# Another division of labour and another token layout in the last normalization of a Mamba and mixture-of-experts layer

### Which function is being tuned?

```python
def _layernorm(x, axis=-1, eps=1e-05):
    m = jnp.mean(x, axis=axis, keepdims=True)
    v = jnp.var(x, axis=axis, keepdims=True)
    return (x - m) / jnp.sqrt(v + eps)

x = _layernorm(x + mamba(x))                    # a selective scan over 512 x 16 states
x = _layernorm(x + top2_of_8_experts(x))        # the last stage normalizes this sum
return x
```

### What does the change do?

SyncE issues the stores after the loads, instead of ScalarE. The last span of two groups is normalized by VectorE with one subtract-and-multiply each, once GpSimd is done with all spans. The addition of epsilon and the negation of the mean move from VectorE to GpSimd. The views of `expert_out` and of the output are turned, so that partition p holds the tokens 32p to 32p + 31 instead of the tokens p, p + 128, and so on.

```diff
-    y_v = d.y[0:TOKENS, :].rearrange("(i p) n -> p i n", p=P)
-    o_v = d.out.rearrange("(i p) n -> p i n", p=P)
+    y_v = d.y[0:TOKENS, :].rearrange("(p i) n -> p i n", p=P)
+    o_v = d.out.rearrange("(p i) n -> p i n", p=P)
+    LAST = G - SIZES[-1]
     @block.sync
...
             sp.dma_start(o[:, lo:hi], y_v[:, lo:hi]).then_inc(t.arena_loaded[m], 16)
+        for lo, hi in spans:
+            if lo < LAST:
+                sp.wait_ge(o_done, hi)
+            else:
+                sp.wait_ge(last_done, hi - lo)
+            sp.dma_start(o_v[:, lo:hi, :], o[:, lo:hi]).then_inc(out_stored, 16)
+        sp.wait_ge(out_stored, 16 * len(spans))
     @block.vector
...
-            dve.wait_ge(stats_done, 2 * m + 2)
-            nc.vector.tensor_scalar(var[:, lo:hi], mv[:, lo:hi, 1], 4.0 * EPS, None, ALU.add).then_inc(moved, 1)
-            nc.vector.tensor_scalar(minus_mean[:, lo:hi], mv[:, lo:hi, 0], -1.0, None, ALU.mult).then_inc(moved, 1)
+        dve.wait_ge(rstd_done, 2 * len(spans))
+        for g in range(LAST, G):
+            nc.vector.tensor_scalar(o[:, g, :], o[:, g, :], mv[:, g, 0:1], rstd[:, g:g + 1], ALU.subtract, ALU.mult)\
+                .then_inc(last_done, 1)
     @block.gpsimd
     def _(pool):
         for m, (lo, hi) in enumerate(spans):
-            pool.wait_ge(moved, 2 * m + 2)
+            pool.wait_ge(stats_done, 2 * m + 2)
+            nc.gpsimd.tensor_scalar(var[:, lo:hi], mv[:, lo:hi, 1], 4.0 * EPS, None, ALU.add).then_inc(rstd_done, 1)
+            if lo < LAST:
+                nc.gpsimd.tensor_scalar(minus_mean[:, lo:hi], mv[:, lo:hi, 0], -1.0, None, ALU.mult)\
+                    .then_inc(moved, 1)
+            pool.wait_ge(rstd_done, 2 * m + 1)
             nc.gpsimd.tensor_tensor(rstd[:, lo:hi], var[:, lo:hi], t.minus_half[:, 0:hi - lo], ALU.pow)\
                 .then_inc(rstd_done, 1)
-            pool.wait_ge(rstd_done, m + 1)
-            nc.gpsimd.tensor_tensor(shift[:, lo:hi], minus_mean[:, lo:hi], rstd[:, lo:hi], ALU.mult)\
-                .then_inc(shift_done, 1)
+            if lo < LAST:
+                pool.wait_ge(rstd_done, 2 * m + 2)
+                pool.wait_ge(moved, m + 1)
+                nc.gpsimd.tensor_tensor(shift[:, lo:hi], minus_mean[:, lo:hi], rstd[:, lo:hi], ALU.mult)\
+                    .then_inc(shift_done, 1)
     @block.scalar
...
-            act.wait_ge(shift_done, m + 1)
-            for g in range(lo, hi):
-                nc.scalar.activation(o[:, g, :], o[:, g, :], ACT.Identity, bias=shift[:, g:g + 1],
-                                     scale=rstd[:, g:g + 1]).then_inc(o_done, 1)
-            act.wait_ge(o_done, hi)
-            act.dma_start(o_v[:, lo:hi, :], o[:, lo:hi]).then_inc(out_stored, 16)
-        act.wait_ge(out_stored, 16 * len(spans))
+            if lo < LAST:
+                act.wait_ge(shift_done, m + 1)
+                for g in range(lo, hi):
+                    nc.scalar.activation(o[:, g, :], o[:, g, :], ACT.Identity, bias=shift[:, g:g + 1],
+                                         scale=rstd[:, g:g + 1]).then_inc(o_done, 1)
```

More of the change, by code:

```diff
@@ L1882, in combine @@
     o_done = sem("c_o_done")
+    last_done = sem("c_last_done")
     out_stored = sem("c_out_stored")
-    y_v = d.y[0:TOKENS, :].rearrange("(i p) n -> p i n", p=P)
-    o_v = d.out.rearrange("(i p) n -> p i n", p=P)
+    y_v = d.y[0:TOKENS, :].rearrange("(p i) n -> p i n", p=P)
+    o_v = d.out.rearrange("(p i) n -> p i n", p=P)
+    LAST = G - SIZES[-1]
     @block.sync
```

### Where does the old version spend its time?

One profiled execution on the slowest core, in us unless ns is written; L12 is line 12 of the kernel. 1 busy time (PEld: TensorE's weight loads), 2 busy tenths in 40 slices (PEclk: granted clock), 3 DMA queues, 4 the chain that ended last, 5 costly groups with the idle time before them and its releaser, 6 DMA issues. The chain is left out here.

```text
span 1480.8 us, 29011 instructions
## 1 busy us (share of the span) xinstructions
PE 1319.2 (89%) x8844; PEld 1096.6 (74%) x8845; DVE 1096.2 (74%) x1839; ACT 1011.1 (68%) x1370; POOL 1066.9 (72%) x970
## 2 busy tenths in 40 slices
PE   4699899999899899899998996099999999999990
PEld 1367678678678677677787785089999999999980
DVE  5779989879989879889788894556566666656554
ACT  4898997997998998989989872233434343433334
POOL 3379888888988998979989997645555555555543
PEclk8699999999999999999999997599999999999995
DMA  7423132132232232232222336332664732622217
GB/s 266 139 65 100 61 107 74 62 101 70 85 118 71 77 112 76 82 118 70 89 88 76 97 97 221 125 74 40 170 153 102 203 92 40 170 39 43 32 22 231
DMA packets 96433, 150.25 MB, mean 101 GB/s; under 512 B 10867, under 2 KB 51443, under 8 KB 96341
## 3 DMA queue, kind: packets, MB, share of 16 engines
q1 hardware_dynamic: 74372, 116.52, 24.6%
q0 software_dynamic: 16704, 27.29, 9.3%
q10 hardware_dynamic: 5264, 5.26, 1.0%
HBM read 100.26 MB, written 48.78 MB: 101 GB/s over the span
## 5 line engine op out<-in xcount | busy, mean ns | idle before, releaser
L1336 POOL TENSOR_TENSOR arena<-arena 128x1024 f32<-128x1024 f32 x256 | 605.6, 2377 | 25.7 <-DVE arena L1035 14.8
L477 PEld LDWEIGHTS d_ps<-ident,arena 128*128 128x128 f32 x2048 | 240.5, 144 | 148.3 <-issue 70.1
L477 PE MATMUL d_ps<-ident,arena 128*128 128x128 f32 x2048 | 323.0, 282 | 29.5 <-DVE arena L1035 26.2
L1035 DVE TENSOR_TENSOR_SCAN arena<-arena,carry,d_ps 128x512 f32<-128x512 f32 x256 | 313.7, 1267 | 45.0 <-PE d_ps L477 44.8
L1035 DVE TENSOR_TENSOR_SCAN arena<-arena,d_ps 128x512 f32<-128x512 f32 x256 | 300.6, 1208 | 59.6 <-PE d_ps L477 58.2
L770 ACT ACTIVATE arena<-u_tok,b_tok 128x512 f32<-128x512 f32 x508 | 324.7, 712 | 18.1 <-PE d_ps L477 17.3
L490 PE MATMUL y_ps<-ident,arena 128*128 128x128 f32 x2048 | 298.0, 275 | 12.2 <-POOL arena L1336 12.2
L1682 ACT ACTIVATE h_t<-ht_ps 128x512 f32<-128x512 f32 x142 | 84.4, 594 | 288.4 <-PE ht_ps L1737 288.4
L788 ACT ACTIVATE arena<-dt,neg_a 128x2048 f32<-128x2048 f32 x128 | 255.4, 1995 | 2.1 <-DVE neg_a L1265 1.1
L490 PEld LDWEIGHTS y_ps<-ident,arena 128*128 128x128 f32 x2048 | 239.3, 142 | 13.9 <-POOL arena L1336 13.8
L1722 PE MATMUL h_ps<-arena,xg_t 128*128 x852 | 217.6, 404 | 0.6 <-issue 0.6
(11 more groups left out here) (221 smaller groups left out, 1595.1 us busy)
## 6 DMA issues: line engine op xcount, KB each, us to landing
arena<-c_rows SPq DMA_DIRECT2D x128, 256.0 KB, 3.3
arena<-weight_parts SPq DMA_DIRECT2D x20, 1024.0 KB, 6.0
weight_parts<-arena SPq DMA_DIRECT2D x64, 256.0 KB, 3.5
xg<-expert_rows POOLq DMA_DIRECT2D x71, 130.0 KB, 2.4
arena<-in_pieces SPq DMA_DIRECT2D x16, 512.0 KB, 7.6
arena<-in_pieces SPq DMA_DIRECT2D x64, 128.0 KB, 3.3
expert_out<-arena SPq DMA_DIRECT2D x1, 4224.0 KB, 14.9
weight_parts<-arena SPq DMA_DIRECT2D x4, 1024.0 KB, 5.0
```

The source lines that it names most:

```text
L477: last = nc.tensor.matmul(d_ps[:, c % 2, j * P:(j + 1) * P], ub[:, g % U_RING, j, c * P:(c + 1) * P], t.ident[:], start=True, stop=True, i ...
L1035: nc.vector.tensor_tensor_scan(h[:, g % H_RING, c, :], decay[:, g % D_RING, c, :], d_ps[:, c % 2, :], 0.0 if i % 2 == 0 else carry[:, n, c ...
L1336: nc.gpsimd.tensor_tensor(h[:, g % H_RING, lo:hi, :], h[:, g % H_RING, lo:hi, :], c_row[:, g % C_RING:g % C_RING + 1, :].broadcast_to([P, ...
```

### What were the times without the change?

| what | before |
|---|---|
| median of 3 runs | 1483.7 us (1483.37 to 1484.91) |
| the profiled execution: time | 1482.52 us |
| the profiled execution: span | 1480.8 us |
| first load of the last stage issued | 1450.89 us |
| first normalization on ScalarE | 1456.24 us |
| last store issued | 1478.23 us |

### Did it help?

New time over old: 0.9974, so close to no change.

| what | before | after |
|---|---|---|
| median of 10 runs each | 1483.74 us | 1480.2 us |
| ratio, with its 95% interval | 1 | 0.9974 (0.9965 to 0.9984) |
| the profiled execution: time | 1482.52 us | 1480.27 us |
| the profiled execution: span | 1480.8 us | 1478.1 us |
| last stage: first load issued | 1450.89 us | 1452.62 us |

The kernel became 0.26% faster, 2.4 to 5.2 us by the interval. The span shrank by 2.7 us, but the last stage alone by 4.4 us: in this profile it began 1.7 us later, behind work that the change does not touch. From here on times of the last stage are therefore counted from the issue of its first load ("into the stage"); in the eight profiles of this study the stage began between 1450.9 and 1454.4 us.

A forecast was written before the change was run, and what follows sets the result against it. ScalarE's chain of normalizing and issuing stores was taken to bound the last stage; issuing the last store 3.5 us earlier, with transfers a close second bound, left 3 to 3.7 us of gain: 1480.3 us, range 1478.3 to 1483.0 us.

The forecast's parts named there:

- ScalarE's alternation of normalizing and issuing: Last stage, from 1458.83 us: ScalarE normalizes four groups in 2.07 us, then pauses 0.46 us around a store, setting the end.
- The size of ScalarE's chain: Last stage: ScalarE needs 15.3 us from about 1459.0 us, done near 1474.3 us; last store issued 3.5 us earlier.
- 0.1 us of wait: Last stage, ScalarE: a semaphore wait of about 0.1 us remains for each span, estimated from gaps of the profile.
- GpSimd's added work: Last stage: two small operations more per span, 1.7 or 1.9 us for four groups, delaying only the start by 0.2 us.
- The end of the stage: After the last store's issue near 1474.7 us: it lands 2.3 us after issue, giving 1477.0 us.
- The sum: Last stage: ScalarE's chain and the transfers give close bounds, 1477.0 and 1477.2 us, leaving 3 to 3.7 us of gain.
- The transfers as a second bound: Last stage: loads and stores fill 24.8 us of all 16 engines, from near 1452.4 us to near 1477.2 us.
- a little: Last stage's transfers: packets of 2 to 4 KB instead of about 1 KB may shorten the 24.8 us bound slightly.
- The strongest way to the other side: Last stage: rows 32 KB apart slow transfers by a quarter, to 31 us; time 1486.5 us; slower by over 0.2%: 0.10.

### Why the time came out as predicted, and which terms were mis-sized

The main cause is that ScalarE no longer issues stores. Each issue, 0.38 us long, kept it from its next group: it paused for 0.46 us. With only the ten stores moved to SyncE and all else as before, the kernel took 0.9970 (0.9957 to 0.9982) of the time before; the whole change took 0.9974 (0.9965 to 0.9984). The other parts together brought nothing more that the time shows: with them the last stage took 25.5 us instead of 26.3 us from its first load's issue to the end of the span, but the time exceeded the span by 2.17 us instead of 1.84 us.

- **What bounds the stage.** The prediction took ScalarE's alternation of normalizing and issuing for the path that sets the end. That was right: the new token layout alone, which cut the transfers' work from 24.8 us to 22.2 us, left the time at 0.9999 (0.9990 to 1.0009), while moving the issues gave the whole gain. The Trainium skill says in "DMA: Bandwidth & Descriptors", "Issuing engines are not separate DMA queues", that starting DMAs from several engines saves only the sequencer's issue time, usually small beside the transfer. The trace agrees: with the stores alone moved from ScalarE to SyncE, which issues the loads too, the transfers took 25.1 us of packet time instead of 24.8 us. The issue time, 0.38 us a store, counted because it lay on the engine that set the end.
- **The size of ScalarE's chain.** The prediction had the 28 groups done in 15.3 us, with 0.1 us of wait for each span, and the last store issued 3.5 us earlier. This step was mis-sized. The groups took 13.86 us, 0.495 us each, with no wait between spans, since GpSimd was ahead. One group by itself takes 0.587 us; groups that follow each other overlap, and a pause cost that overlap too: with only the stores moved, ScalarE's last 30 groups took 14.99 us instead of 19.37 us, 0.55 us for each of eight pauses and not 0.46 us. No run shows the 0.1 us of wait. The last store was issued 22.4 us into the stage instead of 27.3 us, 4.9 us earlier. The Trainium skill puts the overlap of back-to-back activations at about 93 ns ("ScalarE: Activation LUTs", "What ACT_TABLE_LOAD costs"); 0.587 - 0.495 = 0.092 us agrees.
- **GpSimd's added work.** Forecast as 1.7 to 1.9 us for four groups and 0.2 us at the start; measured 1.72 us, and 1.88 us instead of 1.69 us from the second span's statistics to its first normalization. Right for these. For a span of two groups, which the prediction did not weigh, GpSimd took 1.35 us against ScalarE's 0.99 us; it had a lead by then and was done with ScalarE's last span 2.7 us before ScalarE.
- **The end of the stage.** The sum took the last store's landing as the end. Before, the span ended 0.4 us after it, and after the change 0.7 us; issue of the last store to end of span grew from 2.57 us to 3.05 us. This took back part of what the chain gave beyond the forecast.
- **The transfers as a second bound.** The prediction put them at 24.8 us, beginning 1.5 us into the stage, so at 26.3 us. With the old layout and the rest of the change the queue was full to the end, 25.0 us of work, and the last store landed 25.8 us into the stage, 1.0 us later than with the new layout. The transfers were close to being the limit, but the new layout lightens them, and the changed kernel ended at 25.5 us, under the 26.3 us. As a bound the sum was too long: from 5 to 15 us into the stage the packet times of the kernel before came to 1.08 times what 16 engines have, so 24.8 us of them can pass in less. The prediction's "a little" for the longer packets was 2.6 us of packet time.
- **The strongest way to the other side,** that rows 32 KB apart slow the transfers by a quarter, fell: they took 22.2 us of packet time instead of 24.8 us. Its time of 1486.5 us was 0.2 us too long by its own terms, as an end at 1483.4 us lies 2.6 us behind the span of 1480.8 us and so gives 1486.3 us.
- **The sum.** The forecast of 1480.3 us met the median of 1480.2 us closer than its terms did, in part by luck. It took 3.0 to 3.7 us off the stage, where the two profiles show 4.4 us: the chain gave 1.4 us more than forecast, and the end of the stage took 0.5 us back. About another 0.5 us was lost where the prediction had no term: the time exceeded the span by 1.69 us before (median of 24 executions) and by 2.17 us after (median of ten). The medians of the time show 3.5 us, and their interval (2.4 to 5.2 us) holds both. The stage's start varied by 3.5 us between profiles, through work that is the same in all kernels.

What stays open: what moving two groups to VectorE is worth by itself. Without it the last store was issued 1.0 us later and the kernel took 0.9982 (0.9972 to 0.9991), but 0.34 us of that came from a load that landed late, and the interval overlaps that of the whole change. Moving the small operations to GpSimd was not tried by itself. Why the time exceeds the span by more after the change is open too: the layout alone left it at 1.67 us, the stores alone brought it to 1.84 us, and everything but the layout to 2.15 us.

### What carries over to other kernels?

Look for DMA issues on the engine that the chain of waits runs through: each costs its issue time and also the overlap between the instructions on either side. Give them to an engine with nothing else to do, and check first that the transfers have room, since the next limit can be near: here 1 KB packets made the last store land 1.0 us later. Where the start of the changed stage varies by as much as the effect, 3.5 us here, measure the stage from its own first instruction, and compare the times too, since part of a gain can be lost outside the span.

### What did the runs show of the hardware?

The same 8.39 MB took 24.8 to 25.1 us of packet time on all 16 DMA engines in packets of 1 KB and 22.2 to 22.3 us in packets of 2 to 4 KB. The packet times overlap, though, more so the shorter ones: from 5 to 15 us into the stage, with the engines full, they came to 1.07 to 1.09 times what 16 engines have at 353 to 360 GB/s, and with the longer packets to 1.02 times at 376 to 380 GB/s. The Trainium skill gives 512 B as the least transfer for line rate ("DMA: Bandwidth & Descriptors", "Specifications"); here packets of twice that still moved about 6% fewer bytes in those ten microseconds than the longer ones, and the measurement decides.

With the longer packets the second or third load landed later in some runs: VectorE waited up to 0.56, 0.80 and 1.33 us for one in three of the four profiles (0.30 us in the fourth), and 0.19 to 0.60 us in those of 1 KB packets. That may be why the 1.0 us that the layout saves at the last landing does not show in the time; this was not tried.

The time from the last store's landing to the end of the span was 0.4 us in both kernels in which ScalarE waited for it, and 0.4 to 1.1 us where SyncE did; what makes the difference was not tried.
